# Halved second stacks, first experts picked by VectorE, and changed slot tables in an attention and expert kernel

### What is the reference?

```python
x = x + ln(attention(ln(x)))          # "A": 16 heads of width 8
y  = ln(x)                            # the inner block starts from the normalised x
n1 = ln(y)
p  = softmax(mean(n1) @ mha_rw + mha_rb)              # route between 2 attentions
y  = y + sum_m p[m] * (attention_m(n1) @ mha_wo[m] + mha_bo[m])   # "B0", "B1"
n2 = ln(y)
topk_p, topk_i = top_k(softmax(mean(n2) @ ffn_rw + ffn_rb), 2)    # 2 of 8 experts
y  = y + sum_k topk_p[k] * (gelu(n2 @ fw1[topk_i[k]]) @ fw2[topk_i[k]])
x  = x + ln(y)
```

### What was edited?

The stacks of the second instance (A 1) are loaded in halves of eight heads, and the second half is issued only when the first shift row of A 0 has landed. In the tables of the slots "attend A3" and "first B0" to "second B0" some stages move by one head, in TensorE's table and in ScalarE's. VectorE picks the first experts' weights of sequence 0, and inverts the first half of the last instance's sums behind that and the scaling; TensorE's first `up` stands before the last product with the values. At the end GpSimd takes the last deviation before its last add, VectorE moves the normalisation of sequence 14 behind the statistics of sequence 15, and makes the last add itself. (The slots "next B0" and "second B0" move alike; one of them is shown.)

```diff
-BY_HALVES = (0, 4)
+BY_HALVES = (0, 1, 4)
...
     "attend A3": [(1, "shift1", "A", 3, "Y"), (2, "norm_x", "A", 4, "X"), (3, "values", "B1", 0, "Y"),
                   (5, "norm1", "A", 1, "Y"), (7, "project", "A", 4, "Y"), (7, "turn1", "A", 2, "X"), (9, "route", "A", 0, "Y"),
-                  (11, "shift0", "B0", 0, "Y"), (14, "turn0", "A", 3, "X")],
-    "first B0": [(2, "shift1", "B0", 0, "Y"), (2, "mix", "B", -1, "X"), (3, "route", "A", 1, "Y"), (4, "project", "B1", 1, "Y"),
-                 (6, "turn1", "A", 3, "X"), (7, "values", "B0", 1, "Y"), (10, "shift0", "B1", 0, "Y"), (15, "turn0", "B0", 0, "X")],
+                  (10, "shift0", "B0", 0, "Y"), (14, "turn0", "A", 3, "X")],
+    "first B0": [(2, "shift1", "B0", 0, "Y"), (2, "mix", "B", -1, "X"), (3, "route", "A", 1, "Y"), (5, "project", "B1", 1, "Y"),
+                 (6, "turn1", "A", 3, "X"), (8, "values", "B0", 1, "Y"), (11, "shift0", "B1", 0, "Y"), (15, "turn0", "B0", 0, "X")],
     "first B1": [(2, "shift1", "B1", 0, "Y"), (3, "values", "B1", 1, "Y"), (6, "norm1", "A", 2, "Y"), (6, "turn1", "B0", 0, "X"),
                  (8, "project", "B0", 2, "Y"), (9, "norm2", "B", -1, "X"), (10, "shift0", "B0", 1, "Y"),
-                 (13, "context", "B0", 0, "X"), (15, "turn0", "B1", 0, "X")],
+                 (12, "context", "B0", 0, "X"), (15, "turn0", "B1", 0, "X")],
     "next B0": [(1, "shift1", "B0", 1, "Y"), (3, "route", "A", 2, "Y"), (4, "turn1", "B1", 0, "X"),
-                (5, "project", "B1", 2, "Y"), (7, "values", "B0", 2, "Y"), (9, "context", "B1", 0, "X"), (10, "shift0", "B1", 1, "Y"),
+                (5, "project", "B1", 2, "Y"), (8, "values", "B0", 2, "Y"), (9, "context", "B1", 0, "X"), (10, "shift0", "B1", 1, "Y"),
...
-        first_stacked = sem("first_stacked")
+        first_stacked = [sem(f"first_stacked{i}") for i in BY_HALVES]
...
                     heads = slice(half * HALF, (half + 1) * HALF)
+                    if known(i) and i == 1 and half == 1:
+                        sp.wait_ge(shift_in[0], 16)
                     for c, n in RUNS:
                         for dst, first in ((qs, 0), (ks, 6 - n)):
                             sp.dma_start(dst[r][KD * c:KD * (c + n), heads, :],
-                                         scratch[r, first:first + n, :, heads].rearrange("c d h n -> (c d) h n")).then_inc((first_stacked, stacked[r])[half], 16)
+                                         scratch[r, first:first + n, :, heads].rearrange("c d h n -> (c d) h n")).then_inc((first_stacked[BY_HALVES.index(i)], stacked[r])[half], 16)
 
             def step(k):
...
-            stack_heads(0, "A", 1)
+            stack_by_halves(0, "A", 1)
             sp.wait_ge(zeroed_act, 4)
             ones_rows(2)
...
-            with pool.Fori(1, NB // 2) as g:
+            with pool.Fori(1, NB // 2 - 1) as g:
                 add_result(2 * g - 1, 1, g)
                 last_std(2 * g, 0)
                 add_result(2 * g, 0, g + 1)
                 last_std(2 * g + 1, 1)
-            add_result(NB - 1, 1, NB // 2)
+            add_result(NB - 3, 1, NB // 2 - 1)
+            last_std(NB - 2, 0)
+            last_std(NB - 1, 1)
+            add_result(NB - 2, 0, NB // 2)
 
         @block.tensor
         def _(pe):
...
-                        pe.wait_ge(first_stacked, 96 * (BY_HALVES.index(i) + 1))
+                        pe.wait_ge(first_stacked[BY_HALVES.index(i)], 96)
                     elif h == HALF:
                         pe.wait_ge(stacked[r], 96 * (turn3(kind, k, off) + 1))
...
+            pe.wait_ge(s_max, 16 * len(INSTANCES))
+            up(0, 0)
             probs_v(end, "B1", 3, 3, 0)
             probs_v(end, "B1", 3, 3, 1)
-            pe.wait_ge(s_max, 16 * len(INSTANCES))
-            up(0, 0)
             work(end, "turn1", "B1", 3, "X")
             pe.wait_ge(e_done, 16 * len(INSTANCES))
             up(1, 1)
...
                 "attend A3": [(1, scale_inner, 1), (2, save_shift, "A", 3, 1), (3, send_shift, "A", 3, 1), (4, save_v, "B1", 0),
                               (4, save_norm_x, 4), (2, save_heads, "A", 2, 1), (6, save_norm1, 1), (8, save_qk, "A", 4, 0), (8, save_qk, "A", 4, 1),
-                              (9, save_qk, "A", 4, 2), (12, route_exp, 0), (12, save_shift, "B0", 0, 0), (13, send_shift, "B0", 0, 0),
+                              (9, save_qk, "A", 4, 2), (10, save_shift, "B0", 0, 0), (11, send_shift, "B0", 0, 0), (12, route_exp, 0),
                               (10, save_heads, "A", 3, 0)],
                 "first B0": [(2, save_shift, "B0", 0, 1), (2, save_heads, "A", 3, 1), (3, send_shift, "B0", 0, 1),
-                            (5, save_qk, "B1", 1, 0), (5, save_qk, "B1", 1, 1), (6, save_qk, "B1", 1, 2),
-                            (8, save_v, "B0", 1), (8, scale_inner, 2), (10, save_heads, "B0", 0, 0), (10, save_shift, "B1", 0, 0),
-                            (11, send_shift, "B1", 0, 0), (12, route_exp, 1)],
+                            (6, save_qk, "B1", 1, 0), (6, save_qk, "B1", 1, 1), (7, save_qk, "B1", 1, 2),
+                            (9, save_v, "B0", 1), (8, scale_inner, 2), (10, save_heads, "B0", 0, 0), (11, save_shift, "B1", 0, 0),
+                            (12, send_shift, "B1", 0, 0), (12, route_exp, 1)],
                 "first B1": [(2, save_shift, "B1", 0, 1), (2, save_heads, "B0", 0, 1), (3, send_shift, "B1", 0, 1), (4, save_v, "B1", 1),
                             (6, save_norm1, 2), (9, save_qk, "B0", 2, 0), (9, save_qk, "B0", 2, 1), (10, save_heads, "B1", 0, 0),
-                            (10, save_qk, "B0", 2, 2), (10, save_norm2, -1), (11, save_shift, "B0", 1, 0), (12, send_shift, "B0", 1, 0),
-                            (14, save_context, "B0", 0)],
+                            (10, save_norm2, -1), (11, save_qk, "B0", 2, 2), (11, save_shift, "B0", 1, 0), (12, send_shift, "B0", 1, 0),
+                            (13, save_context, "B0", 0)],
...
             act.wait_ge(pv, 4 * len(INSTANCES) - 2)
-            pick_experts(0, 0)
+            act.wait_ge(w1_picked, 2)
             pick_experts(1, 1)
             end = TAIL_STEP
...
                 "last B1": [(0, make_shift, "B1", 3, 1, 1), (0, normalise, "B0", 3, 0), (1, second_block, 2, 4), (7, invert_sums, "B0", 3, 1),
-                            (8, normalise, "B0", 3, 1), (15, invert_sums, "B1", 3, 0)],
+                            (8, normalise, "B0", 3, 1)],
...
-            def finish(b, par, scale):
+            def finish(b, par, scale, norm_last=False):
 
                 base = NF * b
                 dve.wait_ge(eo_ps, b + 1)
                 wait(dve, fn, 2 * (b - 1))
                 alone(dve, passed["dve"])
                 dve.tensor_tensor(z[par][:, :], (o_ps, s_ps[2])[par][:, 0:T], ys[:, bass.ds(b * T, T)], ALU.add).then_inc(fz, 1)
-                if not (known(b) and b == 0):
+                if not (known(b) and b == 0) and not norm_last:
                     last_norm(b - 1, 1 - par)
                 stats(fz, base, 1, tile_of(z[par]), f"f{par}")
                 if scale:
                     scale_experts(b + 2, par)
                 aggregate(fz, base, 3, f"f{par}")
                 add_eps(fz, base, 5, f"f{par}", EPS_OUTER)
+                if norm_last:
+                    last_norm(b - 1, 1 - par)
...
             dve.wait_ge(pv, 4 * len(INSTANCES) - 2)
+            for e in range(TOPK):
+                expert = dve.value_load(taken_i[0:1, e:e + 1], min_val=0, max_val=NE - 1)
+                dve.tensor_copy(w1s[0][:, e, :], w1[:, bass.ds(expert, 1), :].rearrange("p o f -> p (o f)")).then_inc(w1_picked, 1)
             for par in range(2):
                 scale_experts(par, par)
             end = TAIL_STEP
+            invert_sums(end, "B1", 3, 0)
             normalise(end, "B1", 3, 0)
             invert_sums(end, "B1", 3, 1)
             normalise(end, "B1", 3, 1)
...
             for par in range(2):
-                finish(NB - 2 + par, par, False)
+                finish(NB - 2 + par, par, False, norm_last=par == 1)
             last_norm(NB - 1, 1)
+            dve.wait_ge(fn, 2 * NB)
+            dve.wait_ge(finished, NB - 1)
+            dve.wait_ge(stored[1], 16 * (NB // 2 - 1))
+            dve.tensor_tensor(result[1][:, :], normed[1][:, :], xs[:, (NB - 1) * T:NB * T], ALU.add).then_inc(finished, 1)
```

More of the change, by code:

```diff
@@ L1017, in _ @@
+                            (13, save_context, "B0", 0)],
                 "next B0": [(1, save_shift, "B0", 1, 1), (2, save_heads, "B1", 0, 1), (2, send_shift, "B0", 1, 1),
                             (6, save_qk, "B1", 2, 0), (6, save_qk, "B1", 2, 1), (7, save_qk, "B1", 2, 2),
-                            (8, save_v, "B0", 2), (10, save_context, "B1", 0), (10, save_heads, "B0", 1, 0), (10, save_shift, "B1", 1, 0),
-                            (11, send_shift, "B1", 1, 0), (12, scale_inner, 3), (13, route_exp, 2)],
```

(6 more changed lines are left out.)

### Where does the old version spend its time?

One profiled execution on the slowest core, in us unless ns is written; L12 is line 12 of the kernel. 1 busy time (PEld: TensorE's weight loads), 2 busy tenths in 40 slices (PEclk: granted clock), 3 DMA queues, 4 the chain that ended last, 5 costly groups with the idle time before them and its releaser, 6 DMA issues.

```text
span 835.7 us, 24912 instructions
## 1 busy us (share of the span) xinstructions
PE 782.8 (94%) x7652; PEld 524.7 (63%) x7652; DVE 701.0 (84%) x1855; ACT 626.7 (75%) x1388; POOL 265.3 (32%) x420
## 2 busy tenths in 40 slices
PE   4788899999999999999999999999999999998995
PEld 2455566666666666666666666666666566655884
DVE  4878899999899998989998999898896977882776
ACT  5477788787887887878788887878786777777651
POOL 5224433242433333414243332422331321100334
PEclk9999999999999999999999999999999999999999
DMA  6542423223222322223222222235522332200011
GB/s 185 102 78 57 90 82 87 78 80 88 83 80 73 89 76 80 86 70 95 70 82 83 76 89 76 77 91 134 129 73 63 80 81 74 79 3 3 26 32 44
DMA packets 59014, 65.25 MB, mean 78 GB/s; under 512 B 6475, under 2 KB 53196, under 8 KB 54540
## 3 DMA queue, kind: packets, MB, share of 16 engines
q1 hardware_dynamic: 57228, 63.74, 29.2%
q10 hardware_dynamic: 1728, 0.79, 0.4%
HBM read 42.69 MB, written 20.97 MB: 76 GB/s over the span
## 4 chain that ended last, share of the span: by engine, by line
PE 72%; issue 6%; ACT 4%; DVE 4%; POOL 2%; DVEq 1%; ACTq 1%; DMA 0%; POOLq 0%
PE o_ps L792 20%; PE e_ps L774 20%; PE s_ps L764 15%; PE miscY L710 4%; PE miscX L685 3%; PE miscY L716 2%; PE miscX L750 2%; ACT probs L893 2%; DVE rowmax L1136 1%; ACT heads_out L899 1%; PE miscX L741 1%; PE miscY L697 1%; POOL result L646 1%; POOL rsf L640 1%; ACTq L912 1%
## 5 line engine op out<-in xcount | busy, mean ns | idle before, releaser
L1136 DVE TENSOR_REDUCE rowmax<-s_ps 128x2 f32<-128x512 f32 x768 | 502.5, 680 | 76.1 <-PE s_ps L764 74.6
L893 ACT ACTIVATE probs<-e_ps 128x512 f32<-128x512 f32 x768 | 443.1, 595 | 130.7 <-PE e_ps L774 118.4
L774 PE MATMUL e_ps<-qs,ks 128*128 128x256 bf16 x1536 | 295.7, 274 | 14.3 <-ACT probs L893 9.3
L764 PE MATMUL s_ps<-ks,qs 126*128 126x256 bf16 x1536 | 295.9, 274 | 5.9 <-DVE rowmax L1136 4.3
L792 PE MATMUL o_ps<-probs,vext 128*32 128x256 f32 x3072 | 205.6, 385 | 0.7 <-ACT probs L893 0.7
L774 PEld LDWEIGHTS e_ps<-qs,ks 128*128 128x128 bf16 x1536 | 114.8, 98 | 133.3 <-ACT probs L893 67.7
L764 PEld LDWEIGHTS s_ps<-ks,qs 126*128 126x128 bf16 x1536 | 148.0, 98 | 32.8 <-DVE rowmax L1136 9.7
L792 PEld LDWEIGHTS o_ps<-probs,vext 128*32 128x32 f32 x3072 | 80.1, 109 | 74.3 <-issue 27.9
L377 POOL TENSOR_TENSOR rest<-qk,parts 128x512 f32<-128x512 f32 x47 | 54.5, 1160 | 202.3 <-ACT parts L933 202.3
L385 POOL TENSOR_TENSOR parts<-rest,parts 128x512 bf16<-128x512 f32 x47 | 54.6, 1162 | 3.8
L899 ACT ACTIVATE heads_out<-o_ps 128x256 f32<-128x256 f32 x96 | 35.4, 369 | 5.8 <-PE o_ps L792 5.7
(11 more groups left out here) (136 smaller groups left out, 838.2 us busy)
## 6 DMA issues: line engine op xcount, KB each, us to landing
part_scratch<-parts SPq DMA_DIRECT2D x48, 384.0 KB, 2.8
qs<-part_scratch SPq DMA_DIRECT2D x46, 192.0 KB
ks<-part_scratch SPq DMA_DIRECT2D x46, 192.0 KB
qs<-part_scratch SPq DMA_DIRECT2D x46, 128.0 KB
ks<-part_scratch SPq DMA_DIRECT2D x46, 128.0 KB
qs<-part_scratch SPq DMA_DIRECT2D x50, 64.0 KB
ks<-part_scratch SPq DMA_DIRECT2D x50, 64.0 KB
w<-fw SPq DMA_DIRECT2D x16, 128.0 KB, 3.0
```

Of the source, the lines that this page charges most:

```text
L764: last = pe.matmul(s_ps[(r + h) % 3][:, q * T:(q + 1) * T], qs[r][0:SHIFT, h, q * 128:(q + 1) * 128], ks[r][0:SHIFT, h, :], start=True, st ...
L774: last = pe.matmul(e_ps[h % 2][:, q * T:(q + 1) * T], ks[r][:, h, q * 128:(q + 1) * 128], qs[r][:, h, :], start=True, stop=True)
L893: act.activation(probs[:, h, :], e_ps[h % 2][:, :], ACT.Exp).then_inc(e_done, 1)
L1136: dve.tensor_reduce(rowmax[:, h // HALF, :, h % HALF:h % HALF + 1], s_ps[(ring3(kind, k, off) + h) % 3][:, :].rearrange("p (q n) -> p q n" ...
```

### How long did it take before?

| | before |
|---|---|
| median time | 837.27 us |
| profiled execution's own time | 837.52 us |
| its span | 835.7 us |
| TensorE busy | 782.8 us (94%) |
| VectorE busy | 701.0 us (84%) |
| ScalarE busy | 626.7 us (75%) |
| granted TensorE clock | 0.998 of full speed |
| first shift row (instance A 0) issued by ScalarE's queue | 27.52 us |
| first shifted scores begin | 34.81 us |
| transposes of the first instance's second shift begin | 35.69 us |
| TensorE's waits on ScalarE's exponentials between 640 and 770 us | 3.3 us in 7 waits |

### Faster or slower?

The kernel now needs 0.6% less time.

The changed kernel takes 832.06 us (median of 6 runs, 831.25 to 833.33) where the kernel before takes 837.09 us beside it. The ratio is 0.994, with a 95% interval of 0.9929 to 0.9951. All executions reported here were fast ones, and the experiments are compared by the ratios of fast runs. The profiled execution took 831.85 us with a span of 830.0 us, against 837.52 and 835.7 us before. The work is not less: the head of the page after shows TensorE as busy as before (782.8 us) and VectorE busier (701.0 us before) in a shorter span.

A forecast was written before the change was run, and what follows sets the result against it. In-order, nearly always busy TensorE was taken to bound the body, latency chains the start and end; 0.9 + 2.0 + 0.2 + 0.8 + 1.3 = 5.2 us off 837.27 gave 832.1 us, range 830.5 to 834.9.

The forecast's parts named there:

- Start: First shifted scores: row lands earlier behind half the stacks, second shift's transpose after head 1 limits; 0.9 us, not 2.28.
- Tables: Tail slots: moved projection takes up to 1.35 us, moved values twice 0.76; 2.0 of 2.87 us counted, VectorE and ScalarE well used.
- The earlier shift of "attend A3": In slot "attend A3": the shift moved earlier adds perhaps 0.2 us of gain.
- Into the experts: Hand-over to experts: picking and scaling fill VectorE's 5.59 us gap, first expert matmuls run under the last exponential; 0.8 us.
- the limit that was named: Into the experts: the saving of the last heads remains the limit, with 0.8 us counted.
- End: Kernel end: block 14's normalisation behind the last statistics, last add on VectorE; 1.3 us, GpSimd's add takes back the rest.
- The named way to slower: Late second halves delay the second shift row at head 8, postponed projections make new tail waits; 839.5 us, slower 0.03.

The follow-up runs named there:

- the tables of the slots behind the loop alone: Only the changed TensorE and ScalarE tables in 'attend A3' and 'first B0' to 'second B0', against the kernel before: 835.66 us, ratio 0.9979.
- the hand-over to the experts alone: Against the kernel before, only VectorE's expert picking, the inversion behind scaling, and TensorE's first expert matmuls before the last values product: 836.32 us, ratio 0.9982.
- the end alone: Against the kernel before, only last deviation before GpSimd's last add, sequence 14's normalisation behind sequence 15's statistics, last add on VectorE: 836.86 us, ratio 0.9986.
- the halved stacks alone: Only the second instance's stacks in halves, with the first shift row between them, against the kernel before: 836.8 us, ratio 0.9988.

### Why was the prediction right, and where its steps were not?

The prediction, 832.1 us, met 832.06 us because four separate gains were each sized about right; that it met it to 0.1 us is luck, as two of its reasons failed, one term brought nothing, a gain of 0.55 us was missing, and single executions spread over 2 us (831.25 to 833.33). The main cause of the measured 5 us is that waits went at four places that set the end, and they add: the tables of the slots behind the loop alone gave 0.21% (ratio 0.9979, interval 0.9967 to 0.9991, about 1.8 us of 838), the hand-over to the experts alone 0.18% (1.5 us), the end alone 0.14% (1.2 us), the halved stacks alone 0.12% (1.0 us). Together this is 5.4 us by the ratios, and 5.0 us was measured with the whole change.

- **Start, 0.9 us forecast, 1.05 us in the trace. The size held, the reason failed.** It was said that a wait of 2.28 us could not come through because TensorE has to transpose the second shift after head 1. With that transpose put one head later nothing moved: 7.60 us between VectorE's second and third shift against 7.59. The limit is VectorE, whose maxima end when they did before (second shift made at 34.37 us, before 34.41) and then follow one another; only the 0.93 us that it had idled there came out. The size depends on the execution: with the tables alone, whose start is that of the kernel before, VectorE idled 0.57 us there and the stretch took 8.23 us, 0.64 us more than with the change.
- **Tables, 2.0 us forecast, 1.93 us in the trace (0.15 to 0.17 us of it also without the changed tables). The removed waits came out as sized; beside them two terms that were not forecast nearly cancel, and that is luck.** The forecast took 2.87 us of removed waits and let a part be lost to busy VectorE and ScalarE. Measured at TensorE's products with the values, the stretch with the wait of 1.35 us gained 1.26 us and those with the two waits of 0.76 us gained 0.44 and 0.45 us, 2.15 us together. Where the rest went no wait in the trace shows, so the reason given for the loss stays open. Not forecast was that the move of the shift's transpose from head 10 to head 11 in the slot "first B0" made a new wait of 0.95 us for the row that hangs on it, which took back 0.91 us. With the transpose back at head 10 that wait was gone and the trace ended 0.7 us earlier. Against it stood a gain of 0.69 us that the forecast had not seen: in the next slot, "first B1", TensorE's wait of 1.22 us for an exponential gave way to shorter ones, the longest 0.34 us. This is read from the two traces and was not run by itself.
- **The earlier shift of "attend A3", 0.2 us forecast: nothing with the whole change.** The row was issued 2.8 us earlier than before (95.11 against 97.90 us), but the scores that need it began only 0.95 us earlier (99.72 against 100.67), less than the lead of 1.06 us over the kernel before that TensorE had ahead of them. With the halved stacks alone, which leave this shift where it was, the lead shrinks there by as much (0.59 to 0.49 us); with the tables alone it grows from 0.42 to 0.79 us. Why that gain is not there beside the halved stacks stays open.
- **Into the experts, 0.8 us forecast, 0.79 us in the trace**, with the limit that was named: the transposes waited 0.51 us for ScalarE's saved heads instead of for VectorE's context. A step was missing: 0.55 us more is gained inside the expert loop, 0.36 us of it by the fifth sequence. The hand-over alone shows it too (0.52 us), the other three parts alone do not. At the entry of its loop over the sequences VectorE's idle time, put down to issue, falls from 0.65 to 0.30 us, while the operations just in front of it take the same time. That the added instructions shift the loop's place in VectorE's program is one way to explain this; it was not tried.
- **End, 1.3 us forecast, 1.23 us in the trace.** It was said that VectorE's wait for GpSimd's add of block 14 takes back the rest of the gain. It does not: that add ends at 826.78 us, and VectorE's own add starts at 827.16 us, right behind its last normalisation. What takes back time is that normalisation, 0.93 us instead of 0.60 us. GpSimd's add runs beside it, from 826.06 us, and the kernels that leave the end alone, with no GpSimd operation there, took 0.60 us for it.
- **The named way to slower** did not happen: the second halves held up no later shift row at the start, and in the slots behind the loop the only new waits of note were the 0.95 us and the 0.34 us above and one of 0.30 us. The halved stacks do bring one new wait, 0.57 us for loaded keys at 82.7 us (0.57 to 0.69 us in all four kernels that have them), but with the whole change the lead over the kernel before is back at 1.06 us some 5 us later.

### What carries over to other kernels?

When a wait is removed, look for the engine that is ready next: a gain ends where another engine's unbroken run of work begins, here VectorE's maxima, and that is read from which engine has no idle time behind the event. When a stage is moved one place later to avoid a wait, follow what hangs on it to its consumer: the row's transfer had less than one head of slack, and the move turned it into a new wait. A sum that comes out right is no proof of its terms; kernels with one part each showed which were right.

### What did the runs show of the hardware that was not expected?

**The clock of the start differs between executions.** The windows of the kernel with the hand-over alone, whose start is that of the kernel before: length, then busy time and count of TensorE, weight loads, VectorE, ScalarE and GpSimd, granted clock, DMA share, GB/s.

```profile
24.00:28.00 4.00, 2.08 (x12) 0.94 (x11) 3.65 (x8) 0.37 (x1) 0.00 (x0) 0.93 0.67 116
28.00:32.00 4.00, 3.91 (x18) 2.62 (x16) 1.78 (x3) 1.67 (x4) 1.15 (x1) 0.63 0.68 90
32.00:36.00 4.00, 1.60 (x8) 1.01 (x9) 2.45 (x7) 0.59 (x1) 1.77 (x3) 0.80 0.31 82
36.00:40.00 4.00, 3.97 (x38) 2.64 (x35) 3.91 (x10) 3.04 (x7) 1.09 (x3) 0.77 0.13 37
```

The rows behind that wait in the same kernel:

```profile
34.79 0.59 PE L774 MATMUL e_ps<-qs,ks 128*128 128x256 bf16 x2 [2.13 <-DMA qs<-shiftrow]
...
35.59 0.63 PE L774 MATMUL e_ps<-qs,ks 128*128 128x256 bf16 x2
```

The clock is a mean over levels of 1.0 and 0.5 (2.4 and 1.2 GHz), and it falls twice here. TensorE was busy 2.08 of the 4 us ahead of the first fall, near 28 us, and 1.60 of 4 us in the stretch with the wait for the row, behind which it falls again. A pair of matmuls takes 0.63 us at the lower level and 0.38 us at the higher, and VectorE's second to third shift takes 9.27 us. The profile of the kernel before has the same wait at a clock of 1.00 from 16 to 44 us, and 8.60 us; that of the tables alone, also at 1.00, has 8.23 us, so the clock is not all that differs. With the halves in place this stretch took 7.59 or 7.60 us in all four traced kernels that have them, though the clock of the whole change was 0.57 from 28 to 32 us; without, it took 8.2 to 9.3 us.

The Trainium skill's page "TensorE: Matmul & The Clock Gate", section "What's actually happening", names the two levels, 1.2 and 2.4 GHz; the trace agrees: from 29 to 30 us the granted clock was 0.50 in this kernel and 1.00 in the kernel before, and the pair takes 0.63 against 0.38 us.

**A neighbour on GpSimd stretches VectorE.** The last normalisation took 0.93 us (0.92 with the end alone) beside GpSimd's add of 128x256 values, where the one before it took 0.62 us beside GpSimd's operation on two values for each partition, and 0.60 us in the kernels without the changed end, where GpSimd did nothing beside it. The changed tables bring three more such cases in the slots behind the loop, of which this is one:

```profile
678.38 1.16 POOL L377 TENSOR_TENSOR rest<-qk,parts 128x512 f32<-128x512 f32 x1 [8.15 <-ACT parts L938]
678.52 1.05 DVE L1159 SCALAR_TENSOR_TENSOR shift<-rowmax,shift 128x16 bf16<-128x16 f32 x1
```

VectorE's operation ends as GpSimd's does, 1.05 us after its start, where it takes 0.15 to 0.18 us elsewhere in this kernel; the kernel before has no such case. The three are 2.6 of the 3.5 us that VectorE is busier with the change. They cost nothing that the trace shows: the lead over the kernel before is 2.68 us in front of this one and behind it (678.43 and 683.31 us). The Trainium skill's page "GPSIMD Engine Reference", section "1. Specifications", lists GpSimd's memory interface as shared with VectorE, with contention for some of VectorE's operations, those with two inputs from that memory among them; the rows agree.
